# Row scores on 48 rows in two row tiles at once, and accumulating transfers issued one pair sum later

## The chip, the cores and the metric

One core of a Trainium2 chip runs the kernel. The metric is device time in microseconds (us) for one execution; the kernel before takes 1216.78 us (median of 3 runs, 1216.39 to 1217.58).

## What is computed

The program normalizes `x` (4 sequences of 1024 positions, 128 features), runs an attention block with 16 heads of 8 features, and then two feed-forward layers. The part that matters here is the attention:

```python
q = _lin(xn, Wq, bq).reshape(b, n, H, HD) / np.sqrt(HD)      # H = 16, HD = 8, n = 1024
k = _lin(xn, Wk, bk).reshape(b, n, H, HD)
score = softmax(einsum('bihd,bjhd->bhij', q, k), axis=-1)
v = _lin(xn, Wv, bv).reshape(b, n, R, HD)                    # R = 8
out = einsum('bhij,bjrd->bihrd', score, v)
comp = softmax(concat([qv, out]) @ Ws.T + bs, axis=3)        # over R
out = (comp * out).sum(axis=3)
```

With 4 sequences and 16 heads there are 64 units `u`, each with a 1024 by 1024 matrix of scores. Queries and keys are float32 numbers that are carried as three bfloat16 parts each (high, mid, low), so that a score is a sum of products of parts along the contraction rows of a bfloat16 matmul.

## The kernel before, in words

**Units, groups, steps.** Four units make a group `G` (16 groups; slot `s` is 0 to 3), and each unit is worked off in eight steps `t` of 128 rows. In every step TensorE, in program order (function `group`, L1169), does three things. `col_scores` (L1149) makes the transposed scores of 128 keys against 1024 queries in two `col_bank`s, with the negative row maximum added through two further contraction rows. `row_scores` (L1130) makes the scores of 128 queries against 1024 keys in two `row_bank`s, only for the row maxima, for the unit that comes 12 steps later (`LEAD`). `values` (L1161) multiplies the probabilities of the step before with the values (float32) into `out_bank`. Every one of the three is written as pairs of matmuls with 64 stationary columns each, one pair member for PSUM partitions 0 to 63 and one for 64 to 127; `row_scores` takes 4 matmuls of 512 columns in each step, contracting 72 rows (all nine products of parts).

**Who waits for whom.** VectorE takes the row maxima (`row_max`, L1327), one reduction of 512 columns for each `row_bank`; `row_scores` of a step waits, bank by bank, for the maximum of the step before (L1134). ScalarE takes the exponentials from `col_bank` into `prob` (L1280). GpSimd adds pairs of exponentials' tiles for the denominators (`pairs`, L1430): the first sum of a half goes to `quad`, the second to `addend`, and right behind the second `quads` (L1441) waits for it and issues an accumulating transfer that adds `addend` onto `quad`. TensorE sums `quad` over partitions into `den_bank` (`denominators`, L995), in steps (s, t) = (0, 6) and (2, 6), two units at a time, with 32 stationary columns. It turns the unit's output in step 6 of every unit (`turn_out`, L1007, 128 stationary columns) and the denominators in (1, 6) (`turn_den`, L1015).

**Mixing.** For each finished group the softmax over R runs on VectorE in small steps spread over slots 1 to 3 (`PLAN`, L1349, `Mixing.step`, L341), in a PSUM bank of its own, `logit_bank`; GpSimd does the two large products (L401, L410).

**Projections.** Five pairs of position tiles are projected in `prepare` (L664). The other eleven are projected in groups 0 to 10 "along" the attention (class `Projections`, L121); GpSimd forms the remainders (`rest`, L215) and SyncE's queue stores the parts to DRAM (`store`, L300: one transfer of queries and three of keys). `load_scores` (L108) brings a unit's operands back with four transfers that repeat rows (72 rows for keys, 72 for queries). The first unit's operands don't pass DRAM: matmuls with 0/1 matrices `pick` repeat the rows on chip (L809).

**After the attention** the feed-forward layers run block by block (L1482); the last group's mixing runs beside their first blocks.

Of the kernel before, what the change touches and what calls it, by code (L numbers as in the profile page):

```python
# [28 lines left out]
PROD_ROWS = PARTS * PARTS * HD  # L45
MAX_PARTS = 2
ROWS = PROD_ROWS + MAX_PARTS
# [8 lines left out]
LOADS = 1 + PARTS  # L56
QUAD_SET = (1, 0, 2, 0)
STORES = 1 + PARTS
DMA = 16
TWO_MINUS_ONES = struct.unpack("<f", struct.pack("<I", 0xBF80BF80))[0]  # L60
# [3 lines left out]
R_BV, R_WS, R_BS, R_BF, R_BR2, R_FB2, N_ROWS = 0, 64, 104, 128, 256, 384, 512  # L64

# [11 lines left out]
class Resident:  # L77


    def __init__(self, nc, ctx):  # L80
# [18 lines left out]
        self.q_op = [sb(f"q_op{s}", [ROWS, SEQ], BF16) for s in range(SLOTS)]  # L99
# [5 lines left out]
        self.q_parts = nc.dram_tensor("q_parts", [PARTS, U, HD, SEQ], BF16, kind="Internal").ap()  # L105
        self.k_parts = nc.dram_tensor("k_parts", [U, PARTS, HD, SEQ], BF16, kind="Internal").ap()

    def load_scores(self, sp, u, slot):  # L108

        sp.dma_start(self.k_op[slot][0:PROD_ROWS, :], self.k_parts[ds(u, 1)].rearrange("u c d s -> u (c d) s")  # L110
                     .to_broadcast([PARTS, PARTS * HD, SEQ])).then_inc(self.operands_in[slot], DMA)
        for m in range(PARTS):
            sp.dma_start(self.q_op[slot][m * PARTS * HD:(m + 1) * PARTS * HD, :],
                         self.q_parts[m, ds(u, 1)].to_broadcast([PARTS, HD, SEQ])).then_inc(self.operands_in[slot], DMA)
# [6 lines left out]
class Projections:  # L121
# [6 lines left out]
    def __init__(self, nc, ctx, sems, res, name, ring, turned, qk, v):  # L128
# [15 lines left out]
        self.parts = sb("parts", [P, PARTS, 2, PAIR_COLS], BF16)  # L144
# [7 lines left out]
        self.rest_ready, self.biased = sem("rest_ready"), sem("biased")  # L152
# [61 lines left out]

    def rest(self, engine, n, c):  # L215
# [4 lines left out]
        dst = self.full[a][:, :, :] if c == 0 else self.parts[a][:, 0, :, :]  # L220
        engine.tensor_tensor(dst, self.full[a][:, :, :], self.parts[a][:, 2 - c, :, :], ALU.subtract).then_inc(done, 1)
# [67 lines left out]
    def part(self, act, n, c):  # L289
# [6 lines left out]
        self.nc.scalar.activation(self.parts[self.at(n)][:, 2 - c, :, :], self.full[self.at(n)][:, :, :],  # L296
# [3 lines left out]
    def store(self, queue, n, pair, q, k, stored):  # L300
# [741 lines left out]
def attention(nc, sems, block, res, firsts, mix, outs, joined, ffw, a):  # L1042

    ctx = ExitStack()
    with ctx:
# [280 lines left out]
        def _(dve):  # L1326
# [83 lines left out]
            for s in range(SLOTS):  # L1410
                last = dve.memset(onehot[:, s, s:s + 1], 1.0)
# [373 lines left out]
```

## Time and profile before

| | |
|---|---|
| median of 3 runs | 1216.78 us (1216.39 to 1217.58) |
| span of the profiled execution | 1215.6 us |
| TensorE matmul busy | 1171.3 us (96%) |
| VectorE, GpSimd, ScalarE busy | 954.5, 953.5, 756.3 us |
| mean granted TensorE clock | 0.988 |

The median of the runs lies 1.2 us above the span of the profiled execution: the span runs from the first to the last instruction, the time also has the little around it. Times in the rows are microseconds from the span's start. PE is TensorE's matmuls, PEld its loads of stationary weights, DVE is VectorE, ACT ScalarE, POOL GpSimd, SP the SyncE queue. A shape such as `72*64` is contraction rows by stationary columns. A float32 matmul appears as two instructions. Consecutive instructions of one line are merged into one row with their count, and the row's length runs to the modelled end of the last, which overlaps what follows; the distance between two rows' starts is what a piece of work costs the engine.

### The profile page before, as it was taken

The page shows a single profiled execution, that of the slowest core. Times are in us where ns is not written, and L with a number is a line of the kernel's source. Part 1 is how long each engine was busy: PE and PEld are TensorE (multiplying, and loading weights), DVE is VectorE, ACT ScalarE, POOL GpSimd, SP SyncE. Part 2 cuts the span into 40 slices and gives each one's busy share as a digit, 9 for nine tenths or more (in the row PEclk, how much of TensorE's full clock was granted, in tenths as well). Part 3 has the DMA queues.
Part 4 walks back from the last instruction along what each step waited for, and adds up shares of the span by engine and source line. Part 5 has one row for each costly group of instructions (what it writes and reads, how often), then busy time and mean ns, then how long its engine had stood idle before and what let it go on. Part 6 is the DMA issues. An engine that isn't in the chain of part 4 may idle for free.

```text
span 1215.6 us, 27630 instructions
## 1 busy us (share of the span) xinstructions
PE 1171.3 (96%) x8021; PEld 542.5 (45%) x8021; DVE 954.5 (79%) x2139; ACT 756.3 (62%) x1461; POOL 953.5 (78%) x564
## 2 busy tenths in 40 slices
PE   4899999999999999999999999999999999997898
PEld 2244444444444444444444444444444444444675
DVE  7876787888888887878787888787888878768762
ACT  4166667666666767666666676666666666664453
POOL 4387898989898898989898989897988878883321
PEclk9699999999999999999999999999999999999999
DMA  5334444443444344434444443444443444330000
GB/s 131 102 68 104 97 93 103 95 105 79 109 97 110 86 100 92 98 86 96 101 91 106 95 105 80 111 99 97 97 97 85 92 95 96 68 71 8 18 26 26
DMA packets 55609, 106.84 MB, mean 88 GB/s; under 512 B 6132, under 2 KB 25044, under 8 KB 55572
## 3 DMA queue, kind: packets, MB, share of 16 engines
q0 software_dynamic: 18784, 67.70, 29.4%
q1 hardware_dynamic: 36006, 38.35, 9.9%
q10 hardware_dynamic: 782, 0.33, 0.1%
q8 instruction: 19, 0.31, 0.1%
q14 instruction: 18, 0.15, 0.0%
HBM read 22.21 MB, written 8.39 MB: 25 GB/s over the span
## 4 chain that ended last, share of the span: by engine, by line
PE 85%; DVE 7%; issue 2%; DMA 1%; DVEq 1%; POOL 1%; ACT 0%; POOLq 0%; ACTq 0%
PE out_bank L1165 33%; PE row_bank L1136 17%; PE col_bank L1155 17%; PE den_bank L1002 5%; DVE rowmax L1330 3%; PE down_bank L1589 2%; PE turn_bank L1011 2%; DVE att_all L391 2%; DMA q_op<-max_rows 1%; PE turn_bank L256 1%; PE mid_bank L1609 1%; DVE norm_normed L586 1%; PE out_bank L1579 1%; PE wide L1579 1%; PE den_bank L1019 1%
## 5 line engine op out<-in xcount | busy, mean ns | idle before, releaser
L1330 DVE TENSOR_REDUCE rowmax<-row_bank 128x1 f32<-128x512 f32 x1024 | 662.8, 685 | 181.8 <-PE row_bank L1136 177.7
L1280 ACT ACTIVATE prob<-col_bank 128x512 f32<-128x512 f32 x1024 | 554.6, 594 | 263.5 <-PE col_bank L1155 262.5
L1165 PE MATMUL out_bank<-prob,v_op 128*64 128x512 f32 x2048 | 534.8, 594 | 0.2 <-ACT prob L1280 0.2
L1439 POOL TENSOR_TENSOR addend<-prob 128x1024 f32<-128x1024 f32 x128 | 323.1, 2524 | 46.7 <-ACT prob L1280 46.7
L1439 POOL TENSOR_TENSOR quad<-prob 128x1024 f32<-128x1024 f32 x128 | 335.0, 2618 | 17.3 <-ACT prob L1280 17.2
L1136 PE MATMUL row_bank<-k_op,q_op 72*64 72x512 bf16 x2048 | 326.8, 387 | 7.1 <-DVE rowmax L1330 4.8
L1155 PE MATMUL col_bank<-q_op,k_op 74*64 74x512 bf16 x2048 | 317.1, 382 | 2.6 <-DMA q_op<-max_rows 1.6
L1155 PEld LDWEIGHTS col_bank<-q_op,k_op 74*64 74x64 bf16 x2048 | 117.9, 109 | 246.2 <-ACT prob L1280 206.5
L1136 PEld LDWEIGHTS row_bank<-k_op,q_op 72*64 72x64 bf16 x2048 | 122.4, 109 | 146.7 <-DVE rowmax L1330 55.1
L1165 PEld LDWEIGHTS out_bank<-prob,v_op 128*64 128x64 f32 x2048 | 153.1, 136 | 67.6 <-issue 8.2
L1444 POOL DMA_DIRECT2D quad<-addend x128 | 112.4, 878 | 77.5 <-POOL addend L1439 72.9
L405 POOL TENSOR_TENSOR product<-mix_in,rows 128x2048 f32<-128x2048 f32 x16 | 77.1, 4816 | 2.0 <-DVE att_all L391 2.0
L578 POOL TENSOR_TENSOR norm_rstd<-norm_moment,minus_half 128x4 f32<-128x4 f32 x16 | 16.6, 1039 | 71.2 <-DVE norm_moment L573 71.1
L391 DVE TENSOR_REDUCE att_all<-product 128x256 f32 (+2 forms) x76 | 70.9, 935 | 0.1
L413 POOL TENSOR_TENSOR product<-mix_in,logit 128x2048 f32<-128x2048 f32 x16 | 60.9, 3805 | 3.6 <-DVE logit L387 3.6
L1002 PE MATMUL den_bank<-quad,onehot 128*32 128x512 f32 x512 | 61.6, 598 | 0.0
L1028 ACT ACTIVATE outT<-out_bank 128x512 f32<-128x512 f32 x64 | 38.2, 598 | 33.1 <-PE out_bank L1165 33.1
L1011 PEld LDWEIGHTS turn_bank<-identf,outT 128*128 128x128 f32 x256 | 26.8, 140 | 52.4 <-issue 52.4
L1267 ACT ACTIVATE max_rows<-turn_bank 16x128 bf16<-16x128 f32 x64 | 17.1, 267 | 48.9 <-PE turn_bank L1146 30.8
L1011 PE MATMUL turn_bank<-identf,outT 128*128 128x128 f32 x256 | 42.0, 286 | 0.3 <-ACT outT L1028 0.3
L355 DVE TENSOR_REDUCE logit_bank<-product 128x32 f32<-128x256 f32 (+1 forms) x60 | 40.3, 672 | 0.0
L1033 ACT ACTIVATE mix_in<-turn_bank 128x512 f32 (+1 forms) x64 | 38.6, 603 | 0.3 <-PE turn_bank L1011 0.3
(207 smaller groups left out, 809.8 us busy)
## 6 DMA issues: line engine op xcount, KB each, us to landing
quad<-addend POOLq DMA_DIRECT2D x128, 512.0 KB, 5.7
k_op<-k_parts SPq DMA_DIRECT2D x63, 144.0 KB
q_op<-q_parts SPq DMA_DIRECT2D x189, 48.0 KB
v_op<-v_all SPq DMA_DIRECT2D x32, 256.0 KB, 5.8
q_parts<-along_parts SPq DMA_DIRECT2D x11, 192.0 KB, 2.1
k_parts<-along_parts SPq DMA_DIRECT2D x33, 64.0 KB, 2.1
out<-y_out SPq DMA_DIRECT2D x8, 256.0 KB, 2.3
q_op<-max_rows SPq DMA_DIRECT2D x64, 4.0 KB
```

The source lines that it names most:

```text
L391: last = self.nc.vector.tensor_reduce(self.res.att[:, ds(b * TB + first, end - first), ds(g * SLOTS * HD, SLOTS * HD)] .rearrange("p e (s ...
L405: pool.tensor_tensor(self.product[:, :, :, :].rearrange("p m r d -> p (m r) d"), self.values_of(G), again(self.res.rows[:, R_WS + QK:R_WS ...
L413: pool.tensor_tensor(self.product[:, :, :, :].rearrange("p m r d -> p (m r) d"), self.values_of(G), spread(self.logit[:, :, :].rearrange(" ...
L1002: last = self.nc.tensor.matmul(self.den_bank[q:q + 32, :], self.onehot[:, slot, :], self.halves(self.quad[:, QUAD_SET[slot], k, :])[:, :, ...
L1011: last = self.nc.tensor.transpose(self.turn_bank[:, c * P:(c + 1) * P], self.outT[:, c * P:(c + 1) * P], self.res.identf[:, :])
L1136: last = nc.tensor.matmul(row_bank[h][c * VW:(c + 1) * VW, :], q_op[slot][0:PROD_ROWS, t * P + c * VW:t * P + (c + 1) * VW], k_op[slot][0: ...
L1155: last = nc.tensor.matmul(col_bank[h][c * VW:(c + 1) * VW, :], k_op[slot][0:ROWS, t * P + c * VW:t * P + (c + 1) * VW], q_op[slot][0:ROWS, ...
L1165: last = nc.tensor.matmul(out_bank[ih * VW:(ih + 1) * VW, :], v_op[slot // 2][:, t, :], outs.halves(prob[:, t, :])[:, :, ih, :], start=(t ...
L1280: nc.scalar.activation(prob[:, t, h * HALF:(h + 1) * HALF], col_bank[h][:, :], ACT.Exp).then_inc(exp_done, 1)
L1330: nc.vector.tensor_reduce(rowmax[:, parity, t, h:h + 1], row_bank[h][:, :], AX.X, ALU.max).then_inc(max_done, 1)
L1439: pool.tensor_tensor(dst, prob[:, 2 * k, :], prob[:, 2 * k + 1, :], ALU.add).then_inc(pair_done, 1)
L1444: pool.dma_start(quad[:, QUAD_SET[slot], k, :], addend[:, k, :], accum_op=ALU.add).then_inc(quad_in[k], DMA)
```

## The change

Row scores contract 48 rows (six products of parts), and the two halves of the keys are two matmuls of 128 stationary columns: the first on contraction rows 0 to 47, the second on rows 64 to 111, each into a bank of its own. The first half's bank is fixed, the second half's alternates between two. TensorE waits once for each step, for the first half's maximum of the step before.

```diff
-                for h in range(2):
-                    if not known_free:
-                        pe.wait_ge(max_done, 2 * TB * v + 2 * t + h - 1)
-                    for c in range(2):
-                        last = nc.tensor.matmul(row_bank[h][c * VW:(c + 1) * VW, :],
-                                                q_op[slot][0:PROD_ROWS, t * P + c * VW:t * P + (c + 1) * VW],
-                                                k_op[slot][0:PROD_ROWS, h * HALF:(h + 1) * HALF],
-                                                start=True, stop=True)
-                    last.then_inc(row_scored, 1)
+                if not known_free:
+                    pe.wait_ge(max_done, 2 * TB * v + 2 * t - 1)
+                for h, e in enumerate(ROW_TILES):
+                    nc.tensor.matmul(row_bank[h * (1 + t % 2)][:, :], q_op[slot][e, t * P:(t + 1) * P],
+                                     k_op[slot][e, h * HALF:(h + 1) * HALF],
+                                     start=True, stop=True).then_inc(row_scored, 1)
```

The column scores contract 122 rows: fifteen blocks of 8 rows, arranged so that the sum is twice the product, and two rows for the maximum, whose factor is now -2; the exponential gets `scale=0.5`. The operands therefore come from DRAM as eight blocks for keys and eight for queries, in five transfers of 64, 56, 64, 48 and 8 rows, none of them repeating rows; the store has seven transfers (five early, two late), of which the last waits for a new operation on GpSimd that doubles two blocks:

```diff
+LARGE_ROWS = 6 * HD
+ROW_TILES = (slice(0, LARGE_ROWS), slice(P // 2, P // 2 + LARGE_ROWS))
+PROD_ROWS = P // 2 + 7 * HD
...
+        rows(self.k_op[slot], 0, self.k_parts, 0, 8)
+        rows(self.k_op[slot], P // 2, self.k_parts, 0, 7)
+        rows(self.q_op[slot], 0, self.q_parts, 0, 8)
+        rows(self.q_op[slot], P // 2, self.q_parts, 0, 6)
+        rows(self.q_op[slot], P // 2 + LARGE_ROWS, self.q_parts, 7, 8)
...
+    def double(self, engine, n):
+
+        engine.wait_ge(self.part_ready[2], n + 1)
+        parts = self.parts[self.at(n)]
+        engine.tensor_tensor(parts[:, 6:8, :], parts[:, 5:2:-2, :], parts[:, 5:2:-2, :],
+                             ALU.add).then_inc(self.doubled, 1)
...
+        queue.wait_ge(self.part_ready[2], n + 1)
+        if early:
+            blocks(self.res.k_parts, 0, 2, K_SLOT)
+            blocks(self.res.k_parts, 2, 4, K_SLOT)
+            blocks(self.res.q_parts, 0, 2, Q_SLOT)
+            blocks(self.res.q_parts, 2, 4, Q_SLOT + 1)
+            blocks(self.res.q_parts, 4, 5, Q_SLOT)
+        if late:
+            blocks(self.res.q_parts, 5, 8, Q_SLOT)
+            queue.wait_ge(self.doubled, n + 1)
+            blocks(self.res.k_parts, 4, 8, K_SLOT + 1)
```

The third row bank is the former `logit_bank`. The mixing's work shares `den_bank` with the denominators (columns 0 to 319). `turn_den` writes only the 32 sums, by matmuls with a picking matrix instead of transposes, and the reduction ahead of the reciprocal is gone. The order of these pieces moves: the denominators to (3, 0) and (1, 0), with a wait for the previous group's weights, ScalarE's copy from (0, 6) to (1, 1), the turn from (1, 6) to (1, 3), the reciprocal from (1, 7) to (1, 4).

```diff
-            last = self.nc.tensor.transpose(self.den_bank[:, c * P:(c + 1) * P], self.denT[:, c * P:(c + 1) * P],
-                                            self.res.identf[:, :])
+            first = DEN_COLS.start + c * 2 * SLOTS
+            last = self.nc.tensor.matmul(self.den_bank[:, first:first + 2 * SLOTS], self.denT[:, c * P:(c + 1) * P],
+                                         self.den_pick[:, :], start=True, stop=True)
...
-                            if s == 2 and not first:
-                                pe.wait_ge(mix.den_ready, G)
-                            if s % 2 == 0:
-                                outs.denominators(pe, u - 2, (s - 2) % SLOTS)
-                                outs.denominators(pe, u - 1, sp_)
...
+                        if (s, t) == (1, 3) and not first:
+                            outs.turn_den(pe, G - 1)
+                        if t == 0 and (s == 3 or s == 1 and not first):
+                            if s == 3 and not first:
+                                pe.wait_ge(mix.weight_ready, G)
+                            outs.denominators(pe, u - 3, (s - 3) % SLOTS)
+                            outs.denominators(pe, u - 2, s - 2 if s == 3 else SLOTS - 1)
```

On GpSimd an accumulating transfer is issued one pair sum after the sum that it adds:

```diff
                         pairs(u, s, k, first and (s == 0 or (s < 3 and k % 2 == 0)))
-                        if k % 2 == 1:
-                            quads(u, s, k // 2)
+                        if k == 0 and not (first and s == 0):
+                            quads(u - 1, (s - 1) % SLOTS, 1)
+                        if k == 2:
+                            quads(u, s, 0)
...
+                        if along and (s, k) == (3, 2):
+                            project.double(pool, G)
```

In `prepare` the picking matrices are filled by thirteen small operations on GpSimd in place of six, the five pairs are stored with five transfers on SyncE's queue (three before) and two on GpSimd's (one before), and GpSimd doubles five times.

## Rows read from the trace of the kernel before

**Rows 1.** The page: busy time by engine, and the chain that ended last.

```profile
PE 1171.3 (96%) x8021; PEld 542.5 (45%) x8021; DVE 954.5 (79%) x2139; ACT 756.3 (62%) x1461; POOL 953.5 (78%) x564
...
PE 85%; DVE 7%; issue 2%; DMA 1%; DVEq 1%; POOL 1%; ACT 0%; POOLq 0%; ACTq 0%
```

**Rows 2.** Windows, two groups: us, PE, PEld, DVE, ACT, POOL busy (count), PEclk, DMA.

```profile
656.30:721.50 65.20, 65.01 (x462) 28.17 (x458) 53.70 (x118) 44.01 (x89) 58.42 (x34) 1.00 0.44 97
...
850.00:915.00 65.00, 64.50 (x454) 28.62 (x452) 52.92 (x101) 41.79 (x82) 53.68 (x27) 1.00 0.42 91
```

**Rows 3.** Timeline of PE, plain steps: start, us, line, op, tile, shape, count.

```profile
613.54 0.60 PE L1155 MATMUL col_bank<-q_op,k_op 74*64 74x512 bf16 x4
613.98 0.60 PE L1136 MATMUL row_bank<-k_op,q_op 72*64 72x512 bf16 x4
614.41 1.02 PE L1165 MATMUL out_bank<-prob,v_op 128*64 128x512 f32 x4
615.27 0.60 PE L1155 MATMUL col_bank<-q_op,k_op 74*64 74x512 bf16 x4
```

**Rows 4.** Timeline of PE, work with 128 stationary columns between such steps.

```profile
597.90 1.06 PE L1165 MATMUL out_bank<-prob,v_op 128*64 128x512 f32 x4
598.89 0.44 PE L247 MATMUL turn_bank<-identf,along_z 128*128 128x128 f32 x2
599.26 0.62 PE L1155 MATMUL col_bank<-q_op,k_op 74*64 74x512 bf16 x4
599.71 0.60 PE L1136 MATMUL row_bank<-k_op,q_op 72*64 72x512 bf16 x4
...
604.62 0.66 PE L1011 MATMUL turn_bank<-identf,outT 128*128 128x128 f32 x4
605.11 0.60 PE L1019 MATMUL den_bank<-identf,denT 128*128 128x128 f32 x4
605.64 0.62 PE L1155 MATMUL col_bank<-q_op,k_op 74*64 74x512 bf16 x4
```

**Rows 5.** Timeline of PE from 604.65: the last matmul ahead of a turn.

```profile
604.09 0.59 PE L1165 MATMUL out_bank<-prob,v_op 128*64 128x512 f32 x1
```

**Rows 6.** Timeline of PE in the preparation: 128, then 64 contraction rows.

```profile
10.11 0.47 PE L831 MATMUL prep<-identf,wq_n 128*128 128x128 f32 x1
10.37 0.42 PE L831 MATMUL prep<-identf,wk_n 128*128 128x128 f32 x1
10.72 0.37 PE L832 MATMUL prep<-identf,wv_n 64*128 64x64 f32 x1
```

**Rows 7.** Timelines of PE and DVE: a large mixing step ahead of a row maximum.

```profile
637.86 2.04 DVE L391 TENSOR_REDUCE att_all<-product 128x1024 f32 x1
639.83 1.27 DVE L1330 TENSOR_REDUCE rowmax<-row_bank 128x1 f32<-128x512 f32 x2
...
640.55 0.41 PE L1136 MATMUL row_bank<-k_op,q_op 72*64 72x512 bf16 x2
641.15 0.41 PE L1136 MATMUL row_bank<-k_op,q_op 72*64 72x512 bf16 x2 [0.19 <-DVE rowmax L1330]
```

**Rows 8.** Timeline of POOL: pair sums and an accumulating transfer.

```profile
612.79 0.87 POOL L1444 DMA_DIRECT2D quad<-addend  x1 [0.58 <-POOL addend L1439]
613.40 2.67 POOL L1439 TENSOR_TENSOR quad<-prob 128x1024 f32<-128x1024 f32 x1
615.73 2.65 POOL L1439 TENSOR_TENSOR addend<-prob 128x1024 f32<-128x1024 f32 x1
```

**Rows 9.** Groups by line: busy us, mean ns, and idle before with its releaser.

```profile
L1444 POOL DMA_DIRECT2D quad<-addend x128 | 112.4, 878 | 77.5 <-POOL addend L1439 72.9 <-issue 4.6
...
L221 POOL TENSOR_TENSOR along_parts<-along_full,along_parts 128x512 bf16<-128x512 f32 x11 | 15.9, 1449 | 0.0
```

**Rows 10.** Timeline of SP at a group's end: stores, loads, the row maxima's transfer.

```profile
641.91 2.23 SPq L309 DMA_DIRECT2D k_parts<-along_parts  x3
...
651.59 0.75 SPq L1091 DMA_DIRECT2D q_op<-max_rows  x1
```

More of the change, by code:

```diff
@@ L97, in __init__ @@
         self.proj = sb("proj", [P, P])
-        self.q_op = [sb(f"q_op{s}", [ROWS, SEQ], BF16) for s in range(SLOTS)]
+        self.q_op = [sb(f"q_op{s}", [P, SEQ], BF16) for s in range(SLOTS)]
         self.k_op = [sb(f"k_op{s}", [P, SEQ], BF16) for s in range(SLOTS)]
@@ L295, in part, with store, blocks @@
             act.wait_ge(self.rest_ready, n + 1)
-        self.nc.scalar.activation(self.parts[self.at(n)][:, 2 - c, :, :], self.full[self.at(n)][:, :, :],
+        self.nc.scalar.activation(self.both(self.at(n), c), self.full[self.at(n)][:, :, :],
                                   ACT.Copy).then_inc(self.part_ready[c], 1)
-    def store(self, queue, n, pair, q, k, stored):
-        queue.wait_ge(self.part_ready[2], n + 1)
+    def store(self, queue, n, pair, early, late, stored):
         heads, cols = ds(pair // (TB // PAIR) * HEADS, HEADS), ds(pair % (TB // PAIR) * PAIR_COLS, PAIR_COLS)
         parts = self.parts[self.at(n)]
-        if q:
-            queue.dma_start(self.res.q_parts[:, heads, :, cols].rearrange("c h d s -> (h d) c s"),
-                            parts[:, :, 0, :]).then_inc(stored, DMA)
-        for c in k:
-            queue.dma_start(self.res.k_parts[heads, c, :, cols], parts[:, c, 1, :]).then_inc(stored, DMA)
+        def blocks(out, begin, end, slot):
+            queue.dma_start(out[begin:end, heads, :, cols].rearrange("b h d s -> (h d) b s"),
+                            parts[:, slot:slot + end - begin, :]).then_inc(stored, DMA)
+        queue.wait_ge(self.part_ready[2], n + 1)
[9 more added lines that the diff above has]
+            blocks(self.res.k_parts, 4, 8, K_SLOT + 1)
 class Mixing:
@@ L761, in _, with root @@
                 pool.dma_start(dst, src).then_inc(rows_in, DMA)
-            for n in range(4):
+            def root(n):
                 a_, b_ = cuts[n % 2], cuts[n % 2 + 1]
@@ L1065, in attention @@
         col_bank = [pb(f"col_bank{n}", [P, HALF]) for n in range(2)]
-        row_bank = [pb(f"row_bank{n}", [P, HALF]) for n in range(2)]
-        logit_bank = pb("logit_bank", [P, HALF])
+        row_bank = [pb(f"row_bank{n}", [P, HALF]) for n in range(3)]
         out_bank, turn_bank = outs.out_bank, outs.turn_bank
@@ L1211, in group @@
                             outs.turn_out(pe, u - 1)
-                            if s == 1 and not first:
-                                outs.turn_den(pe, G - 1)
+                        if (s, t) == (1, 3) and not first:
[5 more added lines that the diff above has]
+                            outs.denominators(pe, u - 2, s - 2 if s == 3 else SLOTS - 1)
                         if along and (s, t) == (1, 3):
@@ L1290, in group @@
                             outs.take_turned(act, u - 1, G if s > 0 else G - 1, (s - 1) % SLOTS)
-                        if t == 6 and s == 0 and not first:
+                        if t == 1 and s == 1 and not first:
                             outs.take_den(act, G - 1)
@@ L1411, in _ @@
                 last = dve.memset(onehot[:, s, s:s + 1], 1.0)
+            last.then_inc(onehot_set, 1)
+            for ih in range(2):
+                last = nc.vector.tensor_tensor(
+                    outs.den_pick[:, ih * SLOTS:(ih + 1) * SLOTS], res.identf[:, 2 * ih * 32:2 * ih * 32 + SLOTS],
+                    res.identf[:, (2 * ih + 1) * 32:(2 * ih + 1) * 32 + SLOTS], ALU.add)
             last.then_inc(onehot_set, 1)
@@ L1477, in _ @@
             group(GROUPS - 1, False, True, False)
+            quads(U - 1, SLOTS - 1, 1)
         return pair_done
```

135 lines of the change are left out of this document (79 added, 56 removed).

## The prediction

> **What bounds the kernel now.** I read the page first, for the engine whose chain ends last: TensorE carries 85% of it, and its matmuls are busy 96% of the span [rows 1]. Then the windows of single groups, since an average over the program hides whether the bound changes: TensorE is busy 65.0 of 65.2 us in a group that also projects, and 64.5 of 65.0 in later ones, while GpSimd has 58.4 and 53.7 and VectorE 53.7 and 52.9 [rows 2]. So nothing but TensorE's own work counts at first; the next engine is GpSimd. Then the timeline, for what a step is made of: column scores 0.43 us (613.54 to 613.98), row scores 0.43, values 0.86, together 1.73, with no gap between them [rows 3]; 32 such steps are 55.4 us of the group. The reader should see there that each block begins just when the last one has streamed.
>
> **Row scores.** The change takes two of the four matmuls out. The two that stay stream 512 columns each, as one pair does now. A pair of column halves costs 0.43/2 = 0.216 us [rows 3]; if two row halves run side by side as two column halves do, row scores fall from 0.43 to 0.216. No row of before shows two row halves side by side; the bounds are 0.216 and, one after the other, 0.43, and I take the first, because the column pair is the nearest row.
>
> But all work in a plain step now uses 64 stationary columns, and the new row scores stand between two such blocks with 128 columns on half the rows. What such an excursion costs is seen where TensorE goes to 128 columns and back. From values at 597.90 over two turns and column scores to row scores at 599.71 are 1.81 us [rows 4]. Values are 0.86, column scores 0.43, and one turn 0.11: four take 0.49 on entry (604.62 to 605.11) and 0.53 on leaving (605.11 to 605.64), that is 4 x 0.11 with a load of weights of 0.05 and an idle 0.09 beside them [rows 4]. So 1.81 - 0.86 - 0.43 - 0.22 = 0.30 us are the price of going and coming back. The entry can be seen by itself: the last values matmul begins at 604.09 [rows 5], streams half of 0.86 = 0.43, and the turn begins not at 604.52 but at 604.62 [rows 4]; 0.10 us pass in which TensorE streams nothing. A change of the rows does the same: from 128 to 64 contraction rows the next transpose comes 0.35 us on, where the one before came after 0.26 [rows 6].
>
> I put the round trip at 0.27 us: two idle stretches of 0.09 to 0.10, a load of 128 columns at 0.05, one of 64 at 0.02 to 0.05, the 0.30 being the case in which the pair ahead did not end together. Per step that is +0.27 - 0.216 = +0.054 us. Of 512 row tiles 500 are scored in the steps and 12 ahead of them, where no mode changes: 500 x 0.054 = **+27 us**, all on TensorE's path. The lower bound has both loads at 0.02: 0.23, so +7 us; the upper one has the two row halves' loads one behind the other and the values' load at 0.05: 0.34, so +62.
>
> The Trainium skill, in "TensorEngine Tiling (Array Packing)", section Key Properties, says that a change of the tiling mode drains TensorE, while a change of tile within a mode does not. The trace agrees, with the 0.09 to 0.10 us above for a change and none inside a plain step; by the rule the sum is the one above, and without it TensorE would lose 500 x 0.216 = 108 us. The same notes, in "TensorE: Matmul & The Clock Gate", Part 3, have matmuls of different row groups start some 4 ns apart; no run here shows that yet.
>
> **Denominators and their turn.** The arithmetic stays; the places move. Now they stand in a row with `turn_out` and share its changes of mode. By themselves at (3, 0) and (1, 0) they add one change each, and `turn_den` at (1, 3) adds two where no projection's turn stands beside it (5 of 16 groups). At 0.13 a change (half of 0.27): 16 x 0.26 + 5 x 0.26 = **+5.5 us**. ScalarE's copy only moves, and the added wait for the mixing's weights at (3, 0) comes two steps after VectorE makes them in (2, 6); row scores and values queue behind it, which is why I name it, but I cost it at nothing.
>
> **Third row bank.** A large mixing step (2.04 us from 637.86) delays the maximum of the first half to 639.83; row scores start at 640.55 and their second half only at 641.15 [rows 7], 0.60 us later where 0.22 would do: 0.38 lost in a group. With the second half's bank alternating only the first half's maximum counts, ready at 639.83 + 0.65 = 640.48, ahead of 640.55. So I take 0.38 as won, 15 times: **-6 us**. What is late next is nothing: VectorE's 53.7 us also lose the reduction ahead of the reciprocal.
>
> **GpSimd.** Each transfer waits 0.58 us for the sum it has just made [rows 8], 72.9 us in all [rows 9]. One sum later it need not wait, and the sum's tail of about 0.3 (recorded 2.67, next one after 2.33 [rows 8]) goes beside it: 8 x 0.88 = 7 us less in a group. The doubling adds about 1.45 (the same size as the remainder [rows 9]) and a wait of 0.58 for that remainder, in 11 groups. GpSimd is idle 6.8 us of 65.2 [rows 2], so I cost both at nothing; if TensorE got faster, GpSimd would be what is late next (the first rival). The buffer `addend` is now written again after three further sums, not four; at 3.5 us a sum that is not a wait.
>
> **Transfers.** SyncE issues seven stores for four and five loads for four, each near 0.75 us (three in 2.23 [rows 10]): +3 us at a group's end. The row maxima's transfer, at 651.59 [rows 10], would start some 1 us later, and the next unit needs it after two further steps and a turn, some 4 us. Cost nothing; with the cover gone, under 1 us in 11 groups.
>
> **Preparation.** More stores on both queues end it about 1 us later, and the first 12 row tiles, paced by VectorE, win about as much from the third bank: **+1 us** with a bound of 2 either way.
>
> **Sum.** 27 + 5.5 - 6 + 1 = +27 us. The profiled span is 1215.6 us and the median of the runs 1.2 above it; so the span becomes 1243 and the time 1217 + 27 = 1244 us. A measurement of this kernel tells about 0.2% from no change, 2.4 us.
>
> **Rivals.**
> *No idle stretch between column and row halves.* Then each step is 1.73 - 0.216 = 1.51, and a projecting group 65.0 - 6.9 - 0.4 = 57.7 us on TensorE. GpSimd has 58.4 - 8 x 0.3 + 2.0 = 58.0 and with a little waiting on both some 59.5 decides: 5.7 us less in 11 groups and some 6 in the other five, 93 in all: **1124 us**, faster. It decides from a round trip under 0.05 us. For it: no row shows this very pair of modes, and two independent halves of the array might be switched without idling. Against: each change that rows show, in columns or in rows, costs 0.09 or more. Chance 0.14.
> *Half of it.* Only one of the two changes idles, or loads go beside it: a round trip of 0.13, -0.08 a step, -40 us and with the rest **1177 us**. It decides from a round trip below 0.216. Rows 4 show both directions paid, rows 6 only one. Chance 0.14.
> *The two halves don't run side by side.* Then the change does not do what it says: row scores stay 0.43 and the round trip comes on top, 500 x 0.27 = 135: **1352 us**. Chance 0.03.
>
> **From this the numbers.** The forecast has 0.69, its own range 1222 to 1268 by the bounds of the loads; 0.08 of it lies within 0.2%. The range of 8 in 10 reaches down over the half case, 1165 to 1268, and leaves out the first rival, the last one and a little above. Faster: 0.14 + 0.14 = 0.28. Slower: 0.61 + 0.03 = 0.64.
>
> **What would show it.** Right: in the timeline of PE a plain step of about 1.78 us, with the row scores' block costing 0.48 to 0.50 instead of 0.43 and their loads of weights beginning only when they do; TensorE still busy or draining all the time; the 0.58 us ahead of the transfers gone and GpSimd idle more. Wrong: a step near 1.51 with TensorE waiting for others and GpSimd busy without a gap; or a distance of 0.43 between the starts of the two halves.

## The result, and the profile after

The changed kernel takes 1241.33 us (median of four runs, 1240.8 to 1241.58), where the kernel before takes 1216.59 in the same comparison: a ratio of 1.0202 (95% interval 1.019 to 1.0214). The profiled span grew from 1215.6 us to 1239.2, by 23.6.

The page of the changed kernel, TensorE's share, the chain that ended last, and two groups (busy us, mean ns of one, idle before):

```profile
PE 1187.8 (96%) x7061; PEld 426.2 (34%) x7061; DVE 953.0 (77%) x2125; ACT 756.4 (61%) x1461; POOL 968.0 (78%) x592
...
PE 91%; DVE 4%; issue 1%; ACT 0%; DMA 0%; POOL 0%; DVEq 0%; ACTq 0%; POOLq 0%
...
L1176 PE MATMUL row_bank<-k_op,q_op 48*128 48x512 bf16 x1024 | 202.7, 392 | 19.1 <-DVE rowmax L1367 10.4
...
L1487 POOL DMA_DIRECT2D quad<-addend x128 | 112.0, 875 | 0.6 <-POOL addend L1482 0.6
```

TensorE has 960 instructions less than in [rows 1] and is busy 16.5 us longer: fewer matmuls, but more time around each. It carries 91% of the chain instead of 85%. GpSimd's wait ahead of its transfers is gone (0.6 us, 77.5 in [rows 9]), and the time did not fall with it. The same stretches as in [rows 2] show the bound where it was (a group that also projects now takes 66.4 us):

```profile
656.30:721.50 65.20, 65.20 (x392) 20.75 (x388) 52.28 (x117) 43.34 (x86) 57.73 (x35) 1.00 0.52 118
850.00:915.00 65.00, 65.00 (x384) 20.06 (x381) 51.73 (x99) 40.79 (x79) 52.27 (x26) 1.00 0.47 103
```

TensorE has no gap left in either, VectorE and GpSimd have some. Where TensorE's time goes is in its timeline, a plain step:

```profile
645.56 0.60 PE L1193 MATMUL col_bank<-q_op,k_op 122*64 122x512 bf16 x4
646.10 0.39 PE L1176 MATMUL row_bank<-k_op,q_op 48*128 48x512 bf16 x2
646.42 1.08 PE L1203 MATMUL out_bank<-prob,v_op 128*64 128x512 f32 x4
647.33 0.60 PE L1193 MATMUL col_bank<-q_op,k_op 122*64 122x512 bf16 x4
```

Read the distances between the starts. From column to row scores they are 0.54 us where they were 0.43 in [rows 3]; from row scores to values 0.32 where 0.216 of streaming would do; from values to column scores 0.91 instead of 0.86. So each change of shape costs about 0.10, the way back another 0.05, 0.25 for the round trip, and the step takes 1.764 instead of 1.729 (means over many steps). That the two row halves run side by side is to be seen in the second row: two matmuls of 0.392 (the page's mean) together last 0.39.

Two other places have grown. The denominators' turn now picks its sums by matmuls:

```profile
613.70 1.08 PE L1203 MATMUL out_bank<-prob,v_op 128*64 128x512 f32 x4
614.71 1.06 PE L1062 MATMUL den_bank<-den_pick,denT 128*128 128x8 f32 x8
615.62 0.41 PE L262 MATMUL turn_bank<-identf,along_z 128*128 128x128 f32 x2
```

Its eight instructions take 0.91 us (614.71 to 615.62), where the four of the transposes took 0.53 to the next block [rows 4]. And the first steps start late. SyncE's queue in the preparation, and the timeline of VectorE, GpSimd and TensorE right behind it:

```profile
32.38 3.99 SPq L321 DMA_DIRECT2D q_parts<-first_parts  x3
...
41.19 0.57 SPq L122 DMA_DIRECT2D v_op<-v_all  x1
```

```profile
42.44 2.88 POOL L1518 TENSOR_TENSOR y_all<-y_all,rows 128x1280 f32<-128x1280 f32 x1 [6.11 <-POOLq L688]
42.45 0.61 PE L1176 MATMUL row_bank<-k_op,q_op 48*128 48x512 bf16 x2 [8.62 <-PEq L688]
...
42.96 2.38 DVE L1452 TENSOR_TENSOR den_pick<-identf 128x4 f32<-128x4 f32 x1
...
45.26 0.15 DVE L1452 TENSOR_TENSOR den_pick<-identf 128x4 f32<-128x4 f32 x1
...
45.33 1.27 DVE L1367 TENSOR_REDUCE rowmax<-row_bank 128x1 f32<-128x512 f32 x2
```

The same places in the kernel before:

```profile
34.05 0.56 SPq L118 DMA_DIRECT2D v_op<-v_all  x1
...
35.75 0.62 PE L1136 MATMUL row_bank<-k_op,q_op 72*64 72x512 bf16 x4 [2.27 <-PEq L667]
...
36.26 0.69 DVE L1330 TENSOR_REDUCE rowmax<-row_bank 128x1 f32<-128x512 f32 x1
```

Three stores take 3.99 us on SyncE's queue, and the preparation's last transfer is issued at 41.19, which was 34.05 before. So the first row scores start at 42.45 instead of 35.75. Then VectorE's first sum of 128 x 4 values lasts 2.38 us beside GpSimd's large sum, and the first maximum starts at 45.33 (36.26 before). The first column scores start at 61.01 instead of 52.74.

**Where the 23.6 us come from.** I compared the starts of the column scores step by step in both traces: 511 steps longer by 0.035 make +17.9; the steps that hold denominators and turns +11.3; waits that are gone in the others -11.6; the late start +8.3; behind the last step -2.3. These add up to 23.6.

Three of these terms need a second look. Of the +11.3, +8.3 are the turn's steps (0.49 in a group that also projects, 0.69 in the others) and +4.1 the denominators' (some 0.28 in a group); -1.1 is a wait in the first group that is gone. Of the -11.6, 1.2 lie in the first group, most of it in one step that took 2.99 us before (from 57.86, granted clock 0.50, TensorE's lower level of 1.2 GHz, up to 60 us) and 2.28 now: that is the clock and not a wait. And the -2.3 can't be put down to the change: in the traces here the stretch behind the last step takes 127.7 to 129.9 us, 129.9 in the kernel before, 128.2 in one that differs from it only in VectorE's plan.

### The profile page after: what moved, and what is told of

It is laid out like the page before. It is cut to its first block, busy times and chain, and to the rows that moved or that the text cites. A ratio compares the mean times of both kernels' runs of the same rounds, so it can differ in the third digit from the quotient of the medians.

```text
span 1239.2 us, 25663 instructions
## 1 busy us (share of the span) xinstructions
PE 1187.8 (96%) x7061; PEld 426.2 (34%) x7061; DVE 953.0 (77%) x2125; ACT 756.4 (61%) x1461; POOL 968.0 (78%) x592
## 4 chain that ended last, share of the span: by engine, by line
PE 91%; DVE 4%; issue 1%; ACT 0%; DMA 0%; POOL 0%; DVEq 0%; ACTq 0%; POOLq 0%
PE out_bank L1203 41%; PE col_bank L1193 19%; PE row_bank L1176 14%; PE den_bank L1044 5%; PE turn_bank L1053 3%; PE down_bank L1637 2%; PE den_bank L1062 1%; PE turn_bank L271 1%; PE mid_bank L1657 1%; DVE norm_normed L607 1%; DVE rowmax L1367 1%; PE turn_bank L282 1%; DVE att_all L412 1%; PE out_bank L1627 1%; PE ff_turn_bank L561 0%
## 5 line engine op out<-in xcount | busy, mean ns | idle before, releaser
L1203 PE MATMUL out_bank<-prob,v_op 128*64 128x512 f32 x2048 | 552.7, 617 | 0.3 <-ACT prob L1317 0.2
L1482 POOL TENSOR_TENSOR quad<-prob 128x1024 f32<-128x1024 f32 x128 | 301.8, 2358 | 110.0 <-ACT prob L1317 109.0
L1482 POOL TENSOR_TENSOR addend<-prob 128x1024 f32<-128x1024 f32 x128 | 312.1, 2438 | 34.8 <-ACT prob L1317 33.6
L1193 PE MATMUL col_bank<-q_op,k_op 122*64 122x512 bf16 x2048 | 317.3, 383 | 0.5 <-DMA q_op<-max_rows 0.4
L1176 PE MATMUL row_bank<-k_op,q_op 48*128 48x512 bf16 x1024 | 202.7, 392 | 19.1 <-DVE rowmax L1367 10.4
L1193 PEld LDWEIGHTS col_bank<-q_op,k_op 122*64 122x64 bf16 x2048 | 113.9, 110 | 249.5 <-ACT prob L1317 204.7
L1203 PEld LDWEIGHTS out_bank<-prob,v_op 128*64 128x64 f32 x2048 | 103.3, 135 | 117.0 <-issue 113.8
L1176 PEld LDWEIGHTS row_bank<-k_op,q_op 48*128 48x128 bf16 x1024 | 49.2, 93 | 229.7 <-DVE rowmax L1367 130.4
L426 POOL TENSOR_TENSOR product<-mix_in,rows 128x2048 f32<-128x2048 f32 x16 | 72.6, 4538 | 2.1 <-DVE att_all L412 2.1
L376 DVE TENSOR_REDUCE den_bank<-product 128x32 f32<-128x256 f32 (+1 forms) x60 | 41.0, 684 | 0.0
```

Of the source, the lines that this page charges most:

```text
L426: pool.tensor_tensor(self.product[:, :, :, :].rearrange("p m r d -> p (m r) d"), self.values_of(G), again(self.res.rows[:, R_WS + QK:R_WS ...
L1176: nc.tensor.matmul(row_bank[h * (1 + t % 2)][:, :], q_op[slot][e, t * P:(t + 1) * P], k_op[slot][e, h * HALF:(h + 1) * HALF], start=True, ...
L1193: last = nc.tensor.matmul(col_bank[h][c * VW:(c + 1) * VW, :], k_op[slot][0:ROWS, t * P + c * VW:t * P + (c + 1) * VW], q_op[slot][0:ROWS, ...
L1203: last = nc.tensor.matmul(out_bank[ih * VW:(ih + 1) * VW, :], v_op[slot // 2][:, t, :], outs.halves(prob[:, t, :])[:, :, ih, :], start=(t ...
L1482: pool.tensor_tensor(dst, prob[:, 2 * k, :], prob[:, 2 * k + 1, :], ALU.add).then_inc(pair_done, 1)
```

## The experiments

### What the new shape costs: two kernels

The first is the kernel before with its row scores in 128 columns, all 72 rows, and nothing else changed: the same streaming, with the change of shape.

```diff
-for c in range(2):
-    last = nc.tensor.matmul(row_bank[h][c * VW:(c + 1) * VW, :],
-                            q_op[slot][0:PROD_ROWS, t * P + c * VW:t * P + (c + 1) * VW],
-                            k_op[slot][0:PROD_ROWS, h * HALF:(h + 1) * HALF], start=True, stop=True)
+last = nc.tensor.matmul(row_bank[h][:, :], q_op[slot][0:PROD_ROWS, t * P:(t + 1) * P],
+                        k_op[slot][0:PROD_ROWS, h * HALF:(h + 1) * HALF], start=True, stop=True)
```

> The kernel before, with row scores as two matmuls of 72 rows and 128 columns in place of four of 64 columns: the same 0.43 us of streaming, in another mode than column scores and values. Theory: the price of going and coming back alone, 0.092 + 0.01 + 0.092 + 0.05 = 0.244 us a step, 500 times, so 1217 + 122 = 1339 us and a plain step of 1.97 us. Rival (only the row halves, or running two of them at once, make TensorE idle): 1217 us.

It took 1332.43 us, 1.0954 of the kernel before (1.0934 to 1.0974). Its timeline:

```profile
616.13 0.60 PE L1135 MATMUL row_bank<-k_op,q_op 72*128 72x512 bf16 x2
616.66 1.08 PE L1163 MATMUL out_bank<-prob,v_op 128*64 128x512 f32 x4
617.57 0.60 PE L1153 MATMUL col_bank<-q_op,k_op 74*64 74x512 bf16 x4
618.11 0.60 PE L1135 MATMUL row_bank<-k_op,q_op 72*128 72x512 bf16 x2
```

From row scores to row scores 1.98 us: 0.25 more than before, and again 0.54, 0.53 (0.43 and 0.10) and 0.91. So going to 128 columns and back costs 0.25 without any row halves.

The second is the changed kernel with all 72 rows and four matmuls of 64 columns, as before; the third bank, the picking and the deferral stay.

```diff
-for h, e in enumerate(ROW_TILES):
-    nc.tensor.matmul(row_bank[h * (1 + t % 2)][:, :], q_op[slot][e, t * P:(t + 1) * P],
-                     k_op[slot][e, h * HALF:(h + 1) * HALF], start=True, stop=True).then_inc(row_scored, 1)
+for h in range(2):
+    for c in range(2):
+        last = nc.tensor.matmul(row_bank[h * (1 + t % 2)][c * VW:(c + 1) * VW, :],
+                                q_op[slot][0:9 * HD, t * P + c * VW:t * P + (c + 1) * VW],
+                                k_op[slot][0:9 * HD, h * HALF:(h + 1) * HALF], start=True, stop=True)
+    last.then_inc(row_scored, 1)
```

> The changed kernel, with row scores as four matmuls of 72 rows and 64 columns again, all else left. Theory (two changes of TensorE's mode in a step, 0.092 us of idling each, plus the loads of weights behind them): the plain step goes from 1.763 back to 1.729 us, 500 times 0.035, so 1224 us. Rival (the step is longer because column scores contract 122 rows or because more bytes move): the row block alone grows by 0.216 us with no idling to win back, or the columns and values stay at their longer times; 1241 us or more.

It took 1227.0 us (1.0085; 1.0069 to 1.01), with the old step:

```profile
615.82 0.60 PE L1196 MATMUL col_bank<-q_op,k_op 122*64 122x512 bf16 x4
616.26 0.60 PE L1177 MATMUL row_bank<-k_op,q_op 72*64 72x512 bf16 x4
616.69 1.02 PE L1206 MATMUL out_bank<-prob,v_op 128*64 128x512 f32 x4
617.55 0.60 PE L1196 MATMUL col_bank<-q_op,k_op 122*64 122x512 bf16 x4
```

So the row tiles cost 14.3 us of the 24.7: 17.9 by the steps, less a start that is 1.4 later here, a stretch behind the last step that is 1.5 longer here, and 0.65 in waits. The other 10 are the rest of the change. The column scores now contract 122 rows instead of 74 and still take 0.43.

### What the third row bank is worth

```diff
-if not known_free:
-    pe.wait_ge(max_done, 2 * TB * v + 2 * t - 1)
 for h, e in enumerate(ROW_TILES):
-    nc.tensor.matmul(row_bank[h * (1 + t % 2)][:, :], q_op[slot][e, t * P:(t + 1) * P],
+    if not known_free:
+        pe.wait_ge(max_done, 2 * TB * v + 2 * t + h - 1)
+    nc.tensor.matmul(row_bank[h][:, :], q_op[slot][e, t * P:(t + 1) * P],
                      k_op[slot][e, h * HALF:(h + 1) * HALF], start=True, stop=True).then_inc(row_scored, 1)
...
-nc.vector.tensor_reduce(rowmax[:, parity, t, h:h + 1], row_bank[h * (1 + t % 2)][:, :], AX.X,
+nc.vector.tensor_reduce(rowmax[:, parity, t, h:h + 1], row_bank[h][:, :], AX.X,
                         ALU.max).then_inc(max_done, 1)
```

> The changed kernel with its row scores in two row banks again (one for each half, each half waiting for the maximum before it); the third bank stands unused. Theory: the third bank took away TensorE's waits for VectorE's row maxima, 0.66 us a group before; without it they come back, perhaps a little smaller since each step is 0.035 us longer: 0.4 to 0.66 us in 16 groups, 1247 to 1252. Besides, the second half then waits for its own maximum, so the two halves no longer always start together. Rival: the longer step alone gives VectorE the time, the bank was worth nothing, and the time stays at 1241.

It took 1263.26 us (1.0383; 1.0369 to 1.0397), 21.9 more than the changed kernel and twice the upper end of what I expected. A group is 1.2 to 1.45 us longer, not 0.66. The timeline at one of its waits:

```profile
671.14 0.60 PE L1193 MATMUL col_bank<-q_op,k_op 122*64 122x512 bf16 x4
671.74 0.39 PE L1176 MATMUL row_bank<-k_op,q_op 48*128 48x512 bf16 x1
672.33 0.39 PE L1176 MATMUL row_bank<-k_op,q_op 48*128 48x512 bf16 x1 [0.21 <-DVE rowmax L1367]
```

Here the second half starts 0.59 us behind the first, for its own bank's maximum, and the step is 0.59 longer than in the changed kernel; other steps are longer by 0.07 to 0.26. The halves stream side by side only when both banks are free at once. With two banks both maxima of the tile before must be in by then, with the third only one.

### What the deferral is worth: four kernels

First the changed kernel with both transfers of a step issued right behind their sums, as before.

```diff
-if k == 0 and not (first and s == 0):
-    quads(u - 1, (s - 1) % SLOTS, 1)
-if k == 2:
-    quads(u, s, 0)
+if k % 2 == 1:
+    quads(u, s, k // 2)
...
-quads(U - 1, SLOTS - 1, 1)
```

> The changed kernel with each accumulating transfer issued right behind its sum again. Theory (TensorE ends every step, GpSimd has 7 us to spare in a group): GpSimd waits some 0.58 us again before each of 128 transfers, 70 us in all, and the time stays within 2 us of 1241. Rival (the later transfers help to hold or cost time, as GpSimd is next in line): 3 us or more either way.

It took 1269.51 us (1.044; 1.0426 to 1.0454), 28 more than the changed kernel: a miss. The timelines of GpSimd, SyncE and TensorE in it, then in the changed kernel:

```profile
600.90 0.88 POOL L1487 DMA_DIRECT2D quad<-addend  x1 [0.58 <-POOL addend L1482]
...
601.37 0.73 SPq L1132 DMA_DIRECT2D q_op<-max_rows  x1
...
603.32 0.62 PE L1193 MATMUL col_bank<-q_op,k_op 122*64 122x512 bf16 x4
...
605.73 0.62 PE L1193 MATMUL col_bank<-q_op,k_op 122*64 122x512 bf16 x4 [0.45 <-DMA q_op<-max_rows]
```

```profile
601.86 0.74 SPq L1132 DMA_DIRECT2D q_op<-max_rows  x1
...
603.34 0.90 POOL L1487 DMA_DIRECT2D quad<-addend  x1
603.73 0.62 PE L1193 MATMUL col_bank<-q_op,k_op 122*64 122x512 bf16 x4
605.51 0.60 PE L1193 MATMUL col_bank<-q_op,k_op 122*64 122x512 bf16 x4
```

Look at the order of the first two rows. Without the deferral a transfer of 512 KB goes out 0.47 us ahead of the 4 KB of row maxima; in the changed kernel it goes out 1.48 behind them. In the trace's records of single packets the maxima's last one has moved 3.73 us after the issue in the first case and 2.02 in the second, and in the first it moves together with the last ones of the large transfer. TensorE needs the maxima 3.65 us after their issue. Of 43 units without the deferral, 42 have the large transfer less than 2 us ahead, and there the last packet comes 3.67 us after the issue in the median; of 44 with it none has, and the median is 1.49.

The Trainium skill, in "DMA: Bandwidth & Descriptors", section Queues, rings and completion order, says that a DMA engine takes turns between queues by whole packets, of typically 9 to 17 descriptors. The trace agrees as far as it goes: its records don't name the engine, but all 128 records of 4096 bytes of the large transfer have started (the last 3.41 us after the maxima's issue) before the first of the maxima's 16 records starts (3.57).

GpSimd's wait of 0.58 us was the other suspect. The two transfers of a step help to tell them apart: both wait, and only the first stands near the maxima.

One kernel defers that one alone:

```diff
-if k == 0 and not (first and s == 0):
-    quads(u - 1, (s - 1) % SLOTS, 1)
 if k == 2:
     quads(u, s, 0)
+if k == 3:
+    quads(u, s, 1)
...
-quads(U - 1, SLOTS - 1, 1)
```

The other defers the second alone:

```diff
 if k == 0 and not (first and s == 0):
     quads(u - 1, (s - 1) % SLOTS, 1)
-if k == 2:
+if k == 1:
     quads(u, s, 0)
```

> The changed kernel with only the first of a step's two accumulating transfers issued one pair sum later; the second goes right behind its sum again. With neither deferred the time was 1269.5. Theory: the price of that run was a collision. Its first transfer (512 KB) was issued 0.03 to 1.67 us ahead of the 4 KB transfer of the column maxima, whose 256-byte packets then moved 2.6 to 4.2 us after the issue (1.5 to 2.0 in the changed kernel, where the quad transfer comes 1.5 us behind), and TensorE waited up to 2.2 us for the maxima, 21 times. The second transfer falls nowhere near the maxima, so it may go at once: 1240 to 1246, projecting groups 66.4 to 66.8. Rival: what costs is GpSimd's wait for its own sum, 0.58 us eight times a group, because GpSimd is full; then each half is worth about half of the 28 us, and this kernel takes about 1255.

> The counterpart: only the second transfer of a step is deferred, the first goes right behind its sum. Collision theory: the first transfer again lies ahead of the maxima in every step, so nearly the whole 28 us stays: 1262 to 1272, with TensorE waiting for the transfer of the maxima in about two steps of a group. Rival (GpSimd's own wait, half for each half): about 1255.

The first took 1241.45 us (1.0202; 1.0187 to 1.0218), the second 1273.0 (1.0465; 1.0449 to 1.0481). The transfers' group on the page of the first, and on that of the second:

```profile
L1487 POOL DMA_DIRECT2D quad<-addend x128 | 113.7, 888 | 39.4 <-POOL addend L1482 36.1
```

```profile
L1487 POOL DMA_DIRECT2D quad<-addend x128 | 112.0, 875 | 38.7 <-POOL addend L1482 37.4
```

GpSimd waits the same 39 us in both. One is as fast as with no wait at all, the other slower than with all of it. So GpSimd's wait at the second transfer costs nothing, and the whole 28 us hang on the first. The maxima's tile (the view that lists who waits for a tile), in the second kernel, from 120 to 850 us:

```profile
  PE col_bank L1193: 16.9, 22
```

In the first kernel this list is empty.

The order of the first transfer and the maxima is most of it, but not all. TensorE has another wait in the second kernel, once in each projecting group, in the same stretch of 120 to 850 us:

```profile
PE col_bank L1193 <- ACT prob L1317: 1.9, 10, 0.2
```

ScalarE's exponentials come late there because ScalarE has waited some 0.75 us for `along_shift` (ten such waits, 7.5 us in the stretch, and none in the changed kernel): the transfer, with its wait, stands ahead of this small operation on GpSimd. Compared step by step with the changed kernel, the second kernel's steps are 28.3 us longer in all: 22.8 are in the last steps of units, where the waits for the maxima are, 3.6 in the steps of this other wait.

Last, the kernel before with the deferral alone.

```diff
-if k % 2 == 1:
-    quads(u, s, k // 2)
+if k == 0 and not (first and s == 0):
+    quads(u - 1, (s - 1) % SLOTS, 1)
+if k == 2:
+    quads(u, s, 0)
...
+quads(U - 1, SLOTS - 1, 1)
```

> The kernel before with the deferral alone: each accumulating transfer is issued one pair sum later, nothing else is changed. In before, two of a step's four maxima transfers in a group go out 0.3 to 1.3 us behind a 512 KB transfer; their packets then move 3.9 to 4.7 us after the issue, and the column scores that need them begin at 5.4, so almost nothing waits (0.5 us in one place of 390 us). Collision theory: the deferral moves the big transfers behind the maxima here too, but there is no wait to remove: no change, 1214 to 1217, with GpSimd's waits for its own sums (77.5 us idle) gone. Rival: GpSimd's 0.58 us, eight times a group, were a price in themselves: 1205 to 1211.

It took 1213.46 us (0.9977; 0.9968 to 0.9986): 3.2 less, just outside what I expected, and not the 6 to 12 of the rival. In the trace the projecting groups of the middle are unchanged (65.22 us). The first group is 2.2 shorter, and in three later ones the wait for the maxima's transfer in their last step (0.7) is gone, while the next group's first step is 0.5 longer for VectorE's maxima. In the first group of the kernel before TensorE waits 0.9 us for ScalarE's exponentials, and ScalarE 1.0 for `along_shift` behind GpSimd's transfer; with the deferral both waits are gone. The other 1.2 us there are the step at the lower clock named above; it is as short in the kernel before with another plan, which defers nothing, so it is not the deferral's.

### What the late start hangs on: three kernels

The first moves the stores of two of the five pairs behind the preparation's end, and the picking sums behind the first 12 row tiles' maxima.

```diff
-for n in range(PAIRS_BEFORE - 1):
+for n in range(PAIRS_BEFORE - 1 - 2):
     project.store(sp, n, n, True, False, project.stored)
...
+for n in range(PAIRS_BEFORE - 1 - 2, PAIRS_BEFORE - 1):
+    firsts.project.store(sp, n, n, True, False, firsts.project.stored)
 firsts.wait_first(sp)
```

> The changed kernel with the stores of the third and fourth pair on SyncE's queue moved behind the preparation's end, and the two sums that fill the picking matrix moved behind the first row maxima. Theory (the start is 8.3 us later because SyncE's queue holds the preparation's end by 6 to 7 us, and because VectorE stands 2.3 us on a small sum beside GpSimd's large one): TensorE's first row scores at 36 to 37 us instead of 42.45, the first row maximum 0.3 us behind them, and 1234 to 1236 us in all, as the second unit's operands come later. Rival (the start is bound by the first operands' transfers anyway): 1240 us or more.

It took 1242.82 us (1.0213; 1.0199 to 1.0227): no gain. The preparation ended 1.7 us earlier and the first maximum began at 41.34, right behind. But the second unit's operands then came late (TensorE waited 2.92 us for them), and the maxima's transfer stood behind the moved stores on SyncE's queue (3.94), so that the column scores began at 62.68. So moved to a later place on the same queue, the stores cost as much there. And SyncE's queue is not all that ends the preparation:

```profile
35.15 0.57 SPq L122 DMA_DIRECT2D v_op<-v_all  x1
...
36.30 0.77 POOL L321 DMA_DIRECT2D k_parts<-first_parts  x1
40.72 2.87 POOL L1520 TENSOR_TENSOR y_all<-y_all,rows 128x1280 f32<-128x1280 f32 x1 [3.65 <-POOLq L688]
```

SyncE's last transfer of the preparation goes out 6.0 us earlier than in the changed kernel, and the end comes only 1.7 earlier, with nothing on SyncE's queue in between. GpSimd's last store is issued at 36.30 (32.76 in the kernel before). What the 3.65 us behind it go into, the trace doesn't show.

The second and third kernels move the picking sums alone: the second behind all 12 tiles' maxima, the third between the first eight and the next four, as here:

```diff
-for ih in range(2):
...
-last.then_inc(onehot_set, 1)
 for t in range(TB):
     for h in range(2):
         row_max(0, 0, t, h)
 for step in range(3):
     split_max(0, 0, step)
+for ih in range(2):
...
+last.then_inc(onehot_set, 1)
 for t in range(LEAD - TB):
```

> The changed kernel with VectorE's two small sums that make the picking columns moved behind the maxima of the first 12 row tiles. In the changed kernel they took 2.38 us for 128 x 4 values, beside a GpSimd sum of 2.88 us, and the first maximum ended its wait behind them; alone they took 0.22 for both. Theory: the first step starts 1.9 to 2.3 us earlier than the changed kernel's 61.01, at 58.7 to 59.1, and the time is 1238.5 to 1239.5. Rival: what holds VectorE there is GpSimd's sum and not the picking; the first maximum then takes the stall over, and the start stays at 61.0 and the time at 1241.

> The changed kernel with the two small picking sums behind the splitting of the first unit's maxima: after GpSimd's two large sums have ended, and before the maxima of the next four row tiles, so that TensorE's wait for the picking columns ends long before its first step. In the run before, with the sums behind all 12 tiles, the maxima began 2.06 us earlier, but TensorE waited 1.52 us for the picking columns at its first step, which began at 60.54. Theory: the maxima again begin at 43.3, the two sums take 0.2, the first step starts at 59.0 to 59.4 (61.01 in the changed kernel) and the time is 1239 to 1240. Rival: another wait, for the operands or for the transfer of the maxima on SyncE's queue, keeps the first step at 60.5 to 61.

The second took 1241.32 us (1.0204; 1.0189 to 1.022), no gain: the maxima began at 43.27, but TensorE waits for the picking columns ahead of its first step, and my edit had put them 1.52 us too late for that. The third took 1239.43 (1.0182; 1.0168 to 1.0195), as expected. Its timeline of VectorE:

```profile
43.48 11.02 DVE L1367 TENSOR_REDUCE rowmax<-row_bank 128x1 f32<-128x512 f32 x16
...
55.10 0.22 DVE L1457 TENSOR_TENSOR den_pick<-identf 128x4 f32<-128x4 f32 x2
```

Both sums take 0.22 us where GpSimd is idle, and the first step starts at 59.30. So 1.7 of the 8.3 us are the sums' place. The rest lies ahead of the preparation's end; taking two pairs' stores off SyncE's queue brought that end forward by 1.7, and whether GpSimd's stores (two for one) hold it for the remainder, no run here tests.

### A version that beats both

First VectorE's plan of the kernel before, so that fewer pieces of the mixing stand right ahead of a row maximum.

```diff
-(3, 1): [("output", 0, 1)],
-(3, 2): [("output", 1, 2)],
-(3, 5): [("output", 2, 3)],
-(3, 6): [("output", 3, 7)],
+(3, 0): [("output", 0, 1)],
+(3, 1): [("output", 1, 2)],
+(3, 2): [("output", 2, 3)],
+(3, 5): [("output", 3, 4)],
+(3, 6): [("output", 4, 7)],
```

> The kernel before, unchanged but for VectorE's plan in the last fourth of a group: the large piece of the output sums (four of eight) starts one step later and single pieces go into the steps ahead of it. Theory: TensorE's waits in a plain group of before (0.38 to 0.66 us, at the step behind the large piece) come from where this piece stands, so moving the pieces gives part of them back without any third bank: 1207 to 1213. Rival: the wait only moves to the step where the large piece now stands, and the time stays at 1216.6.

It took 1213.51 us (0.998; 0.9971 to 0.9989), half a microsecond above what I expected. (The expectation has the large piece of four start one step later; what the edit does is to make it three pieces, in the same step.) The first step of a projecting group fell from 2.29 to 1.81 us, but in the groups' eighth step a wait for the maxima's transfer came up. That is what the deferral moves out of the way, so both together:

> The kernel before with the later large mixing piece (1213.5 by itself) and the deferral. In that kernel VectorE's waits of the row maxima are gone from the plain groups and a wait for the maxima's transfer has taken their place (0.8 us in three places of 390 us, 0.14 in each projecting group). Theory: the deferral puts the big transfers behind the maxima and takes that wait away: 1210 to 1213. Rival: what is left of the waits comes from the maxima being late themselves, and the time stays at 1213.5.

It took 1206.84 us (0.9922; 0.9909 to 0.9936), better than expected, 9.8 less than the kernel before. The windows of two of its groups, a projecting one and a later one, which are 64.8 and 62.8 us long, where they were 65.2 and 63.5 before:

```profile
635.00:699.80 64.80, 64.80 (x462) 28.29 (x460) 53.74 (x120) 44.08 (x88) 57.97 (x35) 1.00 0.44 98
827.50:890.30 62.80, 62.80 (x442) 27.99 (x440) 51.57 (x102) 40.36 (x79) 52.37 (x27) 1.00 0.43 94
```

TensorE has no gap in either, with the old step of 1.729. Alone the two edits are worth 3.1 and 3.2 us, together 9.8: each uncovers the wait that the other removes.

## Why the prediction was right, and where its terms were not

The direction came from the mechanism: the round trip costs more than the matmuls that it saves. That the total came within 3 us is luck: four terms are off by -9, +6, -6 and +7 us, and these nearly cancel. The upper end of the stated range doesn't come out of its own bound either: 1217 + 62 + 0.5 is 1279, not 1268. By its steps:

- **Row scores**, +27: measured +17.9. The halves run side by side, both changes of shape idle TensorE by the 0.09 to 0.10 read from [rows 4, 5]. The size was off by the load of 128 columns, put at 0.05: on the way in nothing of it shows beside the idle 0.10, and the loads cost only 0.05 on the way back. The round trip is 0.25 instead of 0.27, and since the term is what it exceeds 0.216 by, a third of the term went. The two rivals with a shorter round trip fall with this and with the kernel of 128 columns, the third one with the halves' 0.39.
- The Trainium skill's 4 ns between the starts of row groups ("TensorE: Matmul & The Clock Gate", Part 3) can now be held against the trace: of the 512 pairs of halves, the second starts 2 to 7 ns behind the first, 3 in the median. The trace agrees.
- **Denominators and their turn**, +5.5: measured +11.3. The denominators came as priced, some 0.28 a group by the comparison of steps where 0.26 was said. The turn is what failed: +8.3 in all where 1.3 was said, since "the arithmetic stays" is wrong: the picking takes 0.91 us where the transposes took 0.53, and the prediction priced only changes of shape.
- **Third row bank**, -6: what is gone against before sums to -11.6, with the 1.2 of the first group. The larger part is VectorE's maxima, 0.5 in a projecting group's first step and 0.2 in others; 0.7 in each of three groups are the maxima's transfer, which the deferral removed. The 0.5 is not the bank's alone: it is gone too in the kernel before with 128 columns, which has two banks and a step longer by 0.25. And the term was asked in the wrong frame: within the changed kernel the bank is worth 21.9, since there a second half that starts later for its own maximum no longer streams beside the first.
- **GpSimd**, 0: right in what was measured, wrong in its reason. The idle 6.8 us of [rows 2] were said to cover the doubling. GpSimd's wait at the second transfer of a step is indeed free, as the kernel that defers only the first shows. But the deferral of the first was worth 28 us, most of it by the order in which two transfers go out, and that was not looked at.
- **Transfers**, 0, "with the cover gone, under 1 us in 11 groups": the transfer that counts was named, what could be ahead of it was not. Behind SyncE's own stores and loads TensorE waits for it once from 120 to 850 us, 0.4 us; behind GpSimd's 512 KB it waited 13.9 us in that stretch where the deferral was undone.
- **Preparation**, +1: measured +8.3 at the first step. The stores were counted and not priced: five on SyncE's queue for three, at up to 1.3 us each here, and two on GpSimd's for one. The preparation's end came 6.7 us later, of which the kernel with moved stores took back 1.7. And a new VectorE operation that the diff shows was not costed.

## What to carry to other kernels

Price a change of matmul shape by its round trip, here 0.25 us, before counting the matmuls it saves: here it saves 0.216. Where a large transfer and a small urgent one leave on different queues, look which is issued first: here most of 28 us hung on it. Two edits that each gain little can hide each other's gain; try them together before dropping either.

## What was unexpected of the hardware

- A VectorE sum of 128 x 4 values took 2.38 us beside a GpSimd sum of 2.88, and with GpSimd idle both sums together took 0.22; row maxima, which read the score bank, ran at their usual pace beside the same GpSimd sums. By "SBUF — State Buffer", section SBUF: two separate sides, of the Trainium skill, a VectorE operation with two SBUF inputs and a GpSimd operation that reads SBUF exclude each other for the whole of the one that started first. The trace agrees: the sum ends as GpSimd's does, at 45.3.
- Going from 64 to 128 stationary columns and back costs the same 0.25 us with row halves and without.
